# Row-tiled maxima and selections, a Gram-product weight bound and six split experts in a fused attention and expert kernel

## The diff under test

- `maximum` becomes `maxima`: two banks are formed together, the products of the one half from rows 0 to 63 and those of the other from rows 64 to 127, with the mask added in four 64 by 64 products a pair.
- `stack_pair` becomes `stack_pairs`: two pairs together, each product from the 32 rows that hold its heads (the columns of `wq` are put in another order for it). `stack_keys` goes through the parts outside and the tiles inside.
- `sum_weights` on ScalarE is gone. TensorE forms the Gram product of the upper 16 bits of all gate and up weights (32 products of 128 by 128, `gram`, on the read weights with a stride of two), VectorE takes its largest entry, POOL the root of that.
- The table of constants is loaded in two transfers, the later tokens' first, the earlier tokens' queries in the second.
- In the last tile handled, the scores of the diagonal block get the mask by a product on TensorE ahead of them; POOL's four selections of that tile are gone.
- Six experts are split, in two parts of 256 tokens each, and VectorE evicts their up products, without the lower bound; POOL's clip now has both bounds. The rings of `glu` and `low` hold six.
- All four engines' job lists are new.

```diff
-CONST = {"cos_q": S, "sin_q": S, "cos_k": P, "sin_k": P, "ones_rows": 1}
+CONST = {"cos_k": P, "sin_k": P, "cos_B": S // 2, "sin_B": S // 2, "ones_rows": 1}
+CONST_A = {"cos_A": S // 2, "sin_A": S // 2}
...
-idle.0.2 xt.B q.B r.B xt.A k v r.A q.A idle.0.7 K.0 pr.B.0 pr.B.1 K.1 M.0.0 M.0.1 M.0.2 idle.0.3 pr.B.2 pr.B.3 M.0.3 pr.B.4
-M.0.4 M.0.5 pr.B.5 pr.B.6 M.0.6 pr.B.7 M.0.7 idle.0.6 M.1.0 pr.A.0 M.1.1 pr.A.1 M.1.2 M.1.3 pr.A.2 M.1.4 idle.0.2 M.1.5 pr.A.3
-M.1.6 M.1.7 idle.0.1 pr.A.4 flip M.2.0 pr.A.5 pr.A.6 spread pr.A.7 T.0 M.2.1 M.2.2 M.2.3 T.1 S.0.3.0 M.2.4 M.2.5 S.0.3.1 M.2.6
-S.0.0.0 S.0.0.1 M.2.7 S.0.1.0 M.3.0 M.3.1 S.0.1.1 S.0.2.0 M.3.2 T.2 S.0.2.1 M.3.3 S.1.3.0 M.3.4 S.1.3.1 M.3.5 S.1.0.0 M.3.6
...
+idle.0.2 idle.0.7 xt.B idle.0.3 xt.A q.B r.B k q.A r.A idle.0.6 v K.0 pr.B.0 K.1 M.0.0 pr.B.1 M.0.1 pr.B.2 pr.B.3 M.0.2 pr.A.0
+M.0.3 idle.0.2 pr.A.1 M.1.0 pr.A.2 M.1.1 T.0 pr.A.3 M.1.2 S.0.3.0 S.0.3.1 M.1.3 S.0.0.0 S.0.0.1 S.0.1.0 M.2.0 S.0.1.1 M.2.1 T.1
+S.0.2.0 idle.0.1 S.0.2.1 M.2.2 gr.0 S.1.3.0 gr.1 M.2.3 S.1.3.1 S.1.0.0 gr.2 M.3.0 gr.3 S.1.0.1 S.1.1.0 S.1.1.1 M.3.1 flip V.0.0
+M.3.2 spread S.1.2.0 S.1.2.1 T.2 V.0.1 M.3.3 S.2.2.0 S.2.2.1 S.2.0.0 M.4.0 S.2.0.1 V.0.2 T.3 M.4.1 S.2.1.0 S.2.1.1 S.3.2.0 V.0.3
...
-SPLIT = 4
-PART_TILES = ((0, 1), (2,), (3,))
+SPLIT = 6
+PART_TILES = ((0, 1), (2, 3))
...
-        RING = 4
-        glu, low, acts = (sb(n, [P, RING, S]) for n in ("glu", "low", "acts"))
-        acc, y_out = sb("acc", [P, NT, D]), sb("y_out", [P, NT, D])
+        RING, ACT_RING = 6, 4
+        glu, low = (sb(n, [P, RING, S]) for n in ("glu", "low"))
+        acts = sb("acts", [P, ACT_RING, S])
+        acc, y_out = (oT[:, t, :].rearrange("p (i d) -> p i d", d=D) for t in (0, 1))
...
+            def late_keys():
+                pool.first(g.memset(mask_t[:].bitcast(F32), 0.0)).then_inc(pads, 1)
+                pool.wait_ge(pads, 3)
+                pool.first(g.affine_select(out=mask_t[:], in_=mask_t[:], compare_op=ALU.is_ge, fill=NEG, base=0,
+                                pattern=[[0, NG], [1, P]], channel_multiplier=-1)).then_inc(late_rdy, 1)
...
+            def weights_root():
+                pool.wait_ge(x_read[0], filled("spread"))
+                pool.first(g.tensor_tensor(w_root[:], w_square[:], half[:], ALU.pow)).then_inc(root_done, 1)
...
-                pool.wait_ge(low_done, turns(e))
-                pool.first(g.tensor_scalar(low[:, e % RING], low[:, e % RING], 2 * LIMIT, None, ALU.min)).then_inc(clip_done, 1)
+                if e < SPLIT:
+                    pool.wait_ge(low_part, turns(e))
+                else:
+                    pool.wait_ge(low_done, e - SPLIT + 1)
+                pool.first(g.tensor_scalar(low[:, e % RING], low[:, e % RING], 0.0, 2 * LIMIT, ALU.max, ALU.min)).then_inc(clip_done, 1)
...
-                for i in range(NT):
-                    for part in range(3):
+                for part in range(3):
+                    for i in range(NT):
...
-            def stack_pair(h, p):
-                at = PAIRS.index((h, p))
+            def stack_pairs(h, k):
                 pe.wait_ge(selq_in, 16)
                 pe.wait_ge(done[f"q2.{h}"], 1)
...
+                two = [PAIRS.index((h, p)) for p in (2 * k, 2 * k + 1)]
...
                 for part in range(3):
-                    last = pe.first(mm(pair_bank(at)[:, HALVES[h]], sel_q[:, p, part, :], q_parts[:, part, HALVES[h]], start=(part == 0), stop=(part == 2)))
-                last.then_inc(pair_rep, 1)
-            def maximum(n, b):
-                c, i, kk = BANKS.index((n, b)), tile_of(n), GROUPS[n][1]
-                half, heads, w = b % 2, HEADS_IN_BANK[i], P * (i + 1)
-                if c >= MAX_BANKS:
-                    pe.wait_ge(mx_red, c - MAX_BANKS + 1)
-                elif c == 2:
-                    pe.wait_ge(done["Kl.1"], 1)
-                    pe.wait_ge(done["Kh.1"], 1)
-                first_pair = PAIRS.index(("B" if i >= 2 else "A", NG * kk + heads * (b // 2)))
+                    for at in two:
+                        p = PAIRS[at][1]
+                        rows = slice(32 * (p % NG), 32 * (p % NG) + 32)
+                        last = pe.first(mm(pair_bank(at)[:, HALVES[h]], sel_q[rows, p, part, :], q_parts[rows, part, HALVES[h]],
+                                  start=(part == 0), stop=(part == 2)))
+                        if part == 2:
+                            last.then_inc(pair_rep, 1)
+            def maxima(n, b):
+                i, kk = tile_of(n), GROUPS[n][1]
+                heads, w = HEADS_IN_BANK[i], P * (i + 1)
+                two = [BANKS.index((n, 2 * b + half)) for half in (0, 1)]
+                for c in two:
+                    if c >= MAX_BANKS:
+                        pe.wait_ge(mx_red, c - MAX_BANKS + 1)
+                    elif c == 2:
+                        pe.wait_ge(done["Kl.1"], 1)
+                        pe.wait_ge(done["Kh.1"], 1)
+                first_pair = PAIRS.index(("B" if i >= 2 else "A", NG * kk + heads * b))
                 pe.wait_ge(pair_stack, max(2, first_pair + heads))
                 pe.wait_ge(done[f"Kl.{kk}"], 1)
                 pe.wait_ge(done[f"Kh.{kk}"], 1)
                 pe.wait_ge(ones_set, 2)
-                bank = max_bank[c % MAX_BANKS][:, 0:heads * w].rearrange("p (h k) -> p h k", h=heads)
-                pe.first(mm(bank[:, :, P * i:w], ident_bf[:], mask[:, 0:heads, :], start=True, stop=False, skip_group_check=True))
+                banks = [max_bank[c % MAX_BANKS][:, 0:heads * w].rearrange("p (h k) -> p h k", h=heads) for c in two]
+                rows = [slice(HALF * half, HALF * half + HALF) for half in (0, 1)]
+                for bank in banks:
+                    for at in rows:
+                        pe.first(mm(bank[at, :, P * i:w], ident_bf[at, at], mask[at, 0:heads, :], start=True, stop=False, skip_group_check=True))
                 for k in range(heads):
-                    last = pe.first(mm(bank[:, k, :], Qs[:, kk, heads * (b // 2) + k, cols(i)], Ks[:, half, kk, 0:w],
-                              start=False, stop=True, skip_group_check=True))
-                last.then_inc(mx_mm, 1)
+                    for half, at in enumerate(rows):
+                        last = pe.first(mm(banks[half][:, k, :], Qs[at, kk, heads * b + k, cols(i)], Ks[at, half, kk, 0:w],
+                                  start=False, stop=True, skip_group_check=True))
+                        if k == heads - 1:
+                            last.then_inc(mx_mm, 1)
...
+                masked = GROUPS[n][0] == NT - 1 and j == i
+                if masked:
+                    pe.wait_ge(late_rdy, 1)
+                    pe.first(mm(ps_s[:, s % SCORE_BANKS, :], ident_bf[:], mask_t[:], start=True, stop=False))
+                pe.first(mm(ps_s[:, s % SCORE_BANKS, :], Ks[:, half, kk, cols(j)], Qs[:, kk, :, cols(i)], start=not masked, stop=True)).then_inc(sc_mm, 1)
...
-                if j == i:
+                if j == i and t < NT - 1:
...
+            def gram(c):
+                pe.wait_ge(gu_in, 16)
+                if free(f"gr.{GRAM - 1}"):
+                    pe.wait_ge(x_read[0], free(f"gr.{GRAM - 1}"))
                 else:
                     pe.wait_ge(done["qs.A"], 1)
+                upper = gu_s[:].rearrange("p e w f -> p (e w f)").bitcast(BF16).rearrange("p (n two) -> p n two", two=2)[:, :, 1]
+                blocks = 2 * E // GRAM
+                for k in range(blocks * c, blocks * (c + 1)):
+                    last = pe.first(mm(x_bank[0][:, 0:P], upper[:, cols(k)], upper[:, cols(k)], start=(k == 0), stop=(k == 2 * E - 1)))
+                if c == GRAM - 1:
+                    last.then_inc(x_fill[0], 1)
...
+                if e >= SPLIT + 2:
+                    pe.wait_ge(low_done, e - SPLIT - 1)
+                elif last_of_bank(e, part):
+                    pe.wait_ge(low_part, last_of_bank(e, part))
...
-            def sum_weights(c):
-                act.wait_ge(gu_in, 16)
-                q = slice(4 * c, 4 * c + 4)
-                act.alone()
-                a.activation(gu_hi[:, q].rearrange("p e w f -> p (e w f)"), gu_s[:, q].rearrange("p e w f -> p (e w f)"), ACT.Abs,
-                             accum_out=w_sum[:, c:c + 1]).then_inc(sum_done, 1)
...
-            def up(e, part=None):
-                act.wait_ge(up_mm, turns(e, part))
+            def up(e):
+                act.wait_ge(up_mm, turns(e))
                 act.wait_ge(biases, 2)
                 if e >= RING:
                     act.wait_ge(act_done, e - RING + 1)
-                at = TOKENS[part]
-                act.first(a.activation(low[:, e % RING, at], ps_s[:, 2 + e % 2, at], ACT.Relu, bias=up_b[:, e:e + 1], scale=w_neg[:])).then_inc(low_done, 1)
+                act.first(a.activation(low[:, e % RING], ps_s[:, 2 + e % 2], ACT.Relu, bias=up_b[:, e:e + 1], scale=w_neg[:])).then_inc(low_done, 1)
...
+            def weights_largest():
```

(71 more changed lines are left out.)

136 lines of the change are left out of this document (59 added, 77 removed).

## The program it belongs to

```python
def _L0_attn_ref(x, wq, wk, wv, wo):          # 16 heads of 8, 4 key/value heads, x [8, 512, 128]
    Bx, Sx, Dx = x.shape
    q = (x @ wq).reshape(Bx, Sx, N_HEADS, HEAD_DIM)
    k = (x @ wk).reshape(Bx, Sx, N_KV_HEADS, HEAD_DIM)
    v = (x @ wv).reshape(Bx, Sx, N_KV_HEADS, HEAD_DIM)
...
    q = _apply_rope(q, cos, sin)
    k = _apply_rope(k, cos, sin)
...
    scores = jnp.einsum('bshd,bthd->bhst', q, k) * scale
    causal = jnp.tril(jnp.ones((Sx, Sx), dtype=bool))
    scores = jnp.where(causal[None, None, :, :], scores, jnp.float32(-jnp.inf))
    attn = jax.nn.softmax(scores, axis=-1)
    out = jnp.einsum('bhst,bthd->bshd', attn, v).reshape(Bx, Sx, Dx)
    return out @ wo

def _L0_ffn_ref(hidden_states, router_w, router_b, gate_up_proj, gate_up_bias, down_proj, down_bias):
...
    logits = x @ router_w + router_b            # 16 experts, the best 4 of each token
    topv, topi = jax.lax.top_k(logits, K)
    topw = jax.nn.softmax(topv, axis=-1)
...
    gu = jnp.einsum('th,ehf->tef', x, gate_up_proj) + gate_up_bias
    gate = jnp.minimum(gu[..., ::2], LIMIT)
    up = jnp.clip(gu[..., 1::2], -LIMIT, LIMIT)
    glu = gate * jax.nn.sigmoid(gate * ALPHA)
    act = (up + 1.0) * glu
    expert_out = jnp.einsum('tei,eih->teh', act, down_proj) + down_bias
    out = jnp.einsum('te,teh->th', scores, expert_out)
...
x = x + _L0_attn_ref(_layernorm(x, axis=-1), ...)
x = x + _L0_ffn_ref(_layernorm(x, axis=-1), ...)
```

## Where the time went without the edit

| what | value |
|---|---|
| median of 3 runs | 112.74 us (111.83 to 112.84) |
| the profiled execution, its time | 112.75 us |
| its span, slowest core | 111.1 us (cores 109.8 to 111.1) |
| TensorE busy | 100.7 us (91%) |
| VectorE busy | 89.2 us (80%) |
| ScalarE busy | 83.7 us (75%) |
| POOL busy | 58.6 us (53%) |
| gating on VectorE (L1002), 16 instructions | 12.8 us |
| weighted sums on VectorE (L1014), 64 instructions | 8.9 + 4.5 + 3.4 + 1.1 us |
| reductions of maxima on VectorE (L922), 44 instructions | 18.0 + 8.9 us |

### One profiled run, no edit

One profiled execution on the slowest core, in us unless ns is written; L12 is line 12 of the kernel. 1 busy time (PEld: TensorE's weight loads), 2 busy tenths in 40 slices (PEclk: granted clock), 3 DMA queues, 4 the chain that ended last, 5 costly groups with the idle time before them and its releaser, 6 DMA issues.

```text
span 111.1 us, 2236 instructions; the slowest of 8 cores (109.8 to 111.1 us)
## 1 busy us (share of the span) xinstructions
PE 100.7 (91%) x750; PEld 63.0 (57%) x750; DVE 89.2 (80%) x262; ACT 83.7 (75%) x173; POOL 58.6 (53%) x70
## 2 busy tenths in 40 slices
PE   4957979999999999999899998889999999999840
PEld 1335747775546364535436576655886676685630
DVE  0667589999899779915977888687899998899980
ACT  4012365897799898999966599999998999998600
POOL 6960000000044529999995721099996696884600
PEclk9999589999999999999999999999999999999998
DMA  1999998500000000000000000000000000000003
GB/s 48 145 288 339 319 326 246 219 0 3 0 0 6 0 0 0 6 0 3 0 0 0 0 6 0 3 0 0 6 0 0 0 3 0 0 0 9 0 0 94
DMA packets 2604, 5.74 MB, mean 52 GB/s; under 512 B 656, under 2 KB 2080, under 8 KB 2336
## 3 DMA queue, kind: packets, MB, share of 16 engines
q1 hardware_dynamic: 2592, 5.60, 17.1%
HBM read 5.33 MB, written 0.26 MB: 50 GB/s over the span
## 4 chain that ended last, share of the span: by engine, by line
PE 54%; DVE 26%; ACT 8%; issue 6%; DMA 2%; POOL 1%; DVEq 0%; POOLq 0%; ACTq 0%
PE ps_s L617 11%; DVE negmax L922 9%; PE ps_s L545 7%; PE ps_o L559 7%; DVE acc L1014 5%; PE ps_m L670 4%; DVE acts L1002 3%; PE ps_m L519 3%; PE ps_x L670 3%; ACT glu L780 3%; PE ps_o L625 3%; ACT low L789 2%; DMA X<-x 2%; PE ps_m L517 2%; PE ps_o L670 2%
## 5 line engine op out<-in xcount | busy, mean ns | idle before, releaser
L417 POOL TENSOR_SCALAR low<-low 128x512 f32<-128x512 f32 x16 | 24.6, 1540 | 10.2 <-ACT low L789 9.4
L402 POOL TENSOR_SCALAR_AFFINE_SELECT probs<-probs 128x512 f32<-128x512 f32 x16 | 9.9, 636 | 28.4 <-ACT probs L745 28.4
L617 PE MATMUL ps_s<-x2hl,gu_hi 128*128 128x512 f16 (+2 forms) x96 | 21.0, 309 | 0.7 <-ACT low L789 0.2
L745 ACT ACTIVATE probs<-ps_s 128x512 f32<-128x512 f32 x40 | 21.0, 614 | 0.8 <-PE ps_s L545 0.5
L922 DVE TENSOR_REDUCE negmax<-ps_m 128x1 f32<-128x512 f32 (+3 forms) x30 | 18.0, 633 | 1.3 <-PE ps_m L519 1.3
L789 ACT ACTIVATE low<-ps_s,up_b,w_neg 128x512 f32<-128x512 f32 (+2 forms) x24 | 15.5, 652 | 0.7 <-PE ps_s L617 0.4
L780 ACT ACTIVATE glu<-ps_s,gate_b,w_neg 128x512 f32<-128x512 f32 (+2 forms) x24 | 15.2, 649 | 0.5 <-PE ps_s L617 0.5
L617 PE MATMUL ps_s<-x2hl,gu_lo 128*128 128x512 f16 (+2 forms) x48 | 14.5, 308 | 0.0
L1002 DVE SCALAR_TENSOR_TENSOR acts<-low,glu 128x512 f32<-128x512 f32 x16 | 12.8, 808 | 1.2 <-ACT glu L794 1.2
L392 POOL TENSOR_SCALAR gu_hi<-gu_s,w_scale 128x512 f16<-128x512 f32 x8 | 13.4, 1677 | 0.2
L545 PE MATMUL ps_s<-Qs,Ks 128*128 128x512 bf16 x40 | 13.5, 381 | 0.0
(11 more groups left out here) (170 smaller groups left out, 187.2 us busy)
## 6 DMA issues: line engine op xcount, KB each, us to landing
gu_s<-gate_up SPq DMA_DIRECT2D x1, 2048.0 KB, 14.4
dn_s<-down SPq DMA_DIRECT2D x1, 1024.0 KB, 14.9
selq_s<-sel_q SPq DMA_DIRECT2D x1, 768.0 KB, 8.3
con<-consts SPq DMA_DIRECT2D x1, 640.5 KB, 6.6
X<-x SPq DMA_DIRECT2D x2, 128.0 KB, 2.6
out<-y_out SPq DMA_DIRECT2D x4, 64.0 KB, 1.6
selk_s<-sel_k SPq DMA_DIRECT2D x1, 192.0 KB, 6.7
w_s<-w_qkv SPq DMA_DIRECT2D x1, 176.0 KB, 3.8
```

The lines of the kernel that those rows point to most:

```text
L417: pool.first(g.tensor_scalar(low[:, e % RING], low[:, e % RING], 2 * LIMIT, None, ALU.min)).then_inc(clip_done, 1)
L617: last = pe.first(mm(bank[:, at], w[:, e, which, :], x2hl[:, xp, at], start=(k == 0), stop=(k == 2)))
L745: act.first(a.activation(probs[:, slot(t, j), kk, half, :], ps_s[:, s % SCORE_BANKS, :], ACT.Exp)).then_inc(exp_done, 1)
```

## Forecast, written ahead of the run

VectorE was to become the limit at about 94 us busy; path gains of 1.5, 1 to 2, 1.5 and 0.5 us minus about 1 us were put at 3.5 to 4 us, giving 109.0 us, range 105.5 to 113.3.

## Timing with the edit

Change in run time: +7.9%.

| | before | after |
|---|---|---|
| median of the timed runs | 112.79 us (111.83 to 112.95) | 121.46 us (121.39 to 121.51) |
| span of the slowest core, profiled | 111.1 us | 119.3 us |
| TensorE busy, granted clock (mean) | 100.7 us, 0.980 | 107.7 us, 0.922 |
| VectorE busy | 89.2 us | 97.4 us |
| ScalarE busy | 83.7 us | 74.0 us |

The changed kernel is slower: ratio 1.0788, 95% interval 1.0727 to 1.0848. All eight cores are slower by about the same (spans 118.2 to 119.3 us), each at a mean clock of 0.922 to 0.937. In some executions of any of these kernels the cores of one die stand at a lower clock and the time is longer; the ratios leave these out, the medians don't.

The account below looks back on a forecast made before the run.

Parts of the forecast that it names:

- The forecast on the clock: TensorE's clock with half-height products: a drop would slow the kernel less than POOL's clip; no size or own chance given.
- the strongest way to a slower kernel: POOL's two-operation clip: from 1540 ns to 2.3 us, sixteen take 37 us, time about 117 us; slower by over 1%: 0.14.
- The engine that sets the pace: Whole kernel: limit moves to VectorE, from 89.2 to about 94 us busy; ScalarE's exponentials pace attention from 30 us on.
- TensorE's saved columns: Maxima and pair products on TensorE: about half the columns go, some 7 us after 2.6 us for Gram product and mask.
- The Gram product: TensorE: Gram product and added mask together cost 2.6 us, already taken off the some 7 us saved.
- VectorE's added evictions: VectorE: twelve 256-column evictions of 0.35 to 0.4 us each, 4.5 us in all; about 1 us lost on the path.
- The sum of the path: Whole kernel: gains in last tile, before first gating, in maxima and at start, minus VectorE's evictions, give 3.5 to 4 us.
- The start: Start of the kernel: 0.5 us gained from the tables of constants.
- the maxima were to bring 1.5 us: Attention's maxima: they come 1.5 us earlier on the path.
- the missing selections: Last tile: about 1.5 us saved without its four POOL selections of 636 ns.
- a freer ScalarE: Between the last tile and the first gating: 1 to 2 us saved because ScalarE has less work.
- The early scores: Start of attention: first scores perhaps 4 us earlier, most of it turned into filled VectorE gaps because maxima release the last groups.

## Looking back

### Why the prediction was wrong

The forecast was 109.0 us, from 112.7 us, and 121.5 us were measured.

**The main cause.** With the change TensorE's granted clock falls to 0.50 (1.2 GHz) on every core for 13 to 17 us between 15 and 33 us, on the slowest core from 15.6 to 32 us; the kernel before had it at 1.00 in that stretch on all cores. With fifteen small filler products in the gaps of TensorE's first 22 us, and nothing else altered, the clock stays near 1.0 and the time falls from 121.46 to 116.85 us (ratio to the kernel before 1.0788 and 1.0421): 4 to 5 us of the loss of 8.7 us. The same within one execution: with the maxima at full height again one core that fell to half clock from 15 to 28 us took 117.1 us and one that did not 112.8 us.

What TensorE did before it fell is seen, and not more. On the slowest core it was busy for 0.87, 0.69 and 0.75 us in the three microseconds from 12 to 15 us, with short row-tiled products and gaps, and the seven fillers that had stood directly ahead of the key stacking now stand earlier; with the fifteen fillers each of these microseconds was 0.88 us busy or more. These three figures alone don't decide it: with the maxima at full height the core that kept its clock shows the same 0.87, 0.69 and 0.75 us. Once down, the clock stayed down although the engine was busy for 4.94 and 5.00 of 5 us from 20 to 30 us, and on the one core with full-height maxima it did so too. The Trainium skill, "TensorE: Matmul & The Clock Gate", "What's actually happening", says that throttled is the default and activity releases it. That the fillers hold the clock agrees with it; that ten microseconds this full did not release it differs, and the measurement stands.

**The forecast on the clock.** The prediction named as the strongest way to a slower kernel POOL's clip, and said that a drop of the clock with half-height products "would do less". This is the step that failed most. The clip did grow, from 1540 to 1937 ns, and ran sixteen times without a gap, but with one operation in it again (1651 ns) the time fell by 0.9 us at most, inside the intervals. The fall of the clock cost over four times that.

**The engine that sets the pace.** The prediction moved the limit to VectorE and said that ScalarE's exponentials pace attention from 30 us on. TensorE was already busy for 5.00 of 5 us from 45 to 50 us before the change, and the Gram product and a mask were added to it. With the change ScalarE waited 7.6 us for score products ahead of its exponentials in place of 0.8 us, and 5.3 us at full clock without row tiles: TensorE, not VectorE, held them.

**TensorE's saved columns.** The prediction took half of the columns of maxima and pair products off TensorE, some 7 us net. For the maxima nothing was saved: a pair of 384-column banks took 0.50 us in row tiles and 2 x 0.23 us at full height, both at full clock; two 512-column banks 0.56 and 0.54 us. The products of a pair run together, but what that saves is gone by the next job; that the four small mask products and the turns between tile forms take it back is read from the trace and not tested. The pair products did get shorter, by a third: at full clock six take 0.43 us up to the next job in place of 0.66 us. Worse, a pair of maxima waits for two of three banks: with the row tiles of the maxima put alone into the kernel before, at full clock, the time rose by 4.9%, TensorE waited 9.9 us for reductions in place of 1.5 us, and VectorE's chain of maxima ended 6 us later. In the new orders this costs less, 1.2 us (116.85 against 115.68 us with all row tiles undone).

**The Gram product.** It was booked as 2.6 us together with a mask, inside that saving. There was no saving, so it stands on a full engine: without it and the few small jobs that use it 1.5 us come back (115.70 to 114.18 us). That it delivers the scale late, at about 43 us in place of 28 us, costs nothing: with constants in its place the times were 121.97 against 121.46 us and 115.70 against 115.68 us.

**VectorE's added evictions.** Estimated at 0.35 to 0.4 us each; one 256-column eviction took 535 ns by its record, and about 0.45 us from start to start. VectorE's busy time went to 97.4 us, not 94 us: the evictions took 6.3 us in place of the estimated 4.5 us, and the gating, counted as unchanged, went from 12.8 to 14.2 us. With one operation in POOL's clip the gating took 11.0 us, so VectorE's gating depends on what POOL does beside it; the prediction had no term for that.

**The sum of the path.** Its terms add up to 3.5 to 4.5 us, not 3.5 to 4 us, and they fail even where the clock holds. Two like cores at a clock of 1.00, the kernel before and the changed one with full-height maxima, show it (spans 109.8 and 112.8 us). The start came 0.65 us earlier (forecast 0.5). The last pair of exponentials came 1.1 us later, where the maxima were to bring 1.5 us. From there to the last tile's input copy 11.2 us passed in place of 10.7 us, where the missing selections were to save 1.5 us; with the scale from constants it was 10.9 us, so POOL's late scalings are not what eats the saving, and the cause stays open. From the input copy to the first gating 9.0 us passed in place of 7.2 us, where the forecast had 1 to 2 us less from a freer ScalarE and 1 us more from VectorE. That these 1.8 us are the evictions' is read from the trace and not shown: a run that gave them to ScalarE, with its list reordered, took 120.2 us, with a TensorE short of work and a falling clock.

**What was right.** The early scores: at full clock the first exponential starts at 24.6 us, 4.5 us earlier than on a like core before, and the forecast said perhaps 4 us. It also said that most of that lead would be lost to VectorE's maxima; it is all lost by the last exponential (58.8 against 57.7 us), to a full TensorE by the waits above. ScalarE lost the work that was booked (its passes over the weights, 5.0 us, and its up evictions from 15.6 to 7.7 us; busy time 83.7 to 74.0 us) and was not the limit. The last stage keeps its length, 31.7 and 31.2 us from the first gating to the last sum.

**The account.** Clock 4 to 5 us, row tiles 1.2 us, Gram product 1.5 us; about 1.6 us are left (114.18 us against 112.61 us), and the 1.8 us ahead of the first gating are my reading of them. What exactly in the new start lets the clock fall, the moved fillers, the shorter products or both, stays open: undoing the maxima alone cured most cores and not all, and no run put the seven fillers back where they had stood.

### What to carry to other kernels

Filler products are part of the kernel's timing: where a change shortens or moves TensorE's work, look at the granted clock by stretches of 1 to 5 us before and after, on all cores, since one core at half clock for 13 us decides the time (117.1 us, the others 112.5 to 115.2 us). Row tiles pay by what they save from the first instruction of a group to the next job, masks and changes of form included, and two banks taken at once from a ring of three let TensorE and the engine that empties them wait for each other. Work moved onto an engine that is busy for 5.00 of 5 us is paid: of four times 0.46 us of Gram products 1.5 us came back when they were left out.

### What was not expected of the hardware

- Two row-tiled products start within 10 ns of each other and run together, but a group of masks and products (2 x 2 masks of 128 columns, 2 products of 384) took 0.50 us, 0.27 us of it from the start of the products to the next job; one 384-column product at full height took 0.16 us up to the next job (30.81 to 30.97 us).
- On POOL a second operation in one pass isn't free: on 128x512 float32 the mean was 1937 ns for `max` and `min` and 1651 ns for `min` in the same place, 1540 ns in the kernel before; the shortest of sixteen was 1913 against 1483 ns.
- VectorE's gating of 128x512, on operands that no edit touched, took 895 ns in the mean beside POOL's clip with two operations and 695 ns beside the clip with one. Why is not shown.
- The clock can stay at half while TensorE is busy for 5.00 of 5 us; fifteen filler products ahead of the fall, and nothing else, kept it at 1.00 on all eight cores.
